# Cross-attention: softmax from scores computed turned, with the row maxima as two contraction rows, and a ring of three

## What was changed

The scores are computed twice. The first time they are computed as before, but only for their row maxima, and 24 heads ahead. The maxima of a batch (112x16) are transposed by TensorE, split in a high and a low part, stored to DRAM and loaded as rows 96 and 97 of the packed queries; the packed keys hold ones there. The second time the scores are computed turned (125 context rows by two heads of 112 queries, minus the maximum), so that ScalarE's exponential writes the probabilities where the values' matmul reads them. The padding of the values is 1 and not 0, so that the sums of the probabilities come out of the same matmul; VectorE shuffles them across partitions, takes the reciprocal of 128x448 numbers and multiplies. VectorE also adds the values' bias from PSUM. The values are weighed for eight heads at a time. Buffers of packed operands and transposed context are three, and the loops over batches are unrolled.

```diff
-    SCORES_AHEAD, TURN_AHEAD = 4, 2
+    MAX_ROWS = 2
+    RING = 3
+    SLOTS = GROUPS
+    HEADS_AHEAD = 24
+    BLOCK = PER_GROUP * T
+    UNITS_B = CC * GROUPS // 2
+    UNITS_Q = UNITS_B // QUADS
+    ST_BANKS = 3
...
-        def score_bank(h):
-            return psum[0:T, SCORE_BANK[h], 0:S]
+        def score_bank(n):
+            return psum[0:T, n % 2]
+        def turned_bank(u):
+            return psum[0:SK, 2 + u % ST_BANKS, 0:2 * BLOCK]
...
+        CTX0, CTX1, K0, K1, MAXT, XNT, QP = range(7)
+        LOW_OF = (K0, K1, MAXT, QP)
+        FIRST_BODY = -3
+        def item_batch(b, k):
+            return b + 1 if k == MAXT else b + 3
+        PROJECT_AT = 3
+        VALUES_AT = {5: 0, 6: 1, 7: 2}
+        def bodies(body):
+            for b in range(FIRST_BODY, B + 1):
+                body(b)
+        def heads_of(b, j):
+            first = H * b + HEADS_AHEAD + 2 * j
+            return [n for n in (first, first + 1) if 0 <= n < H * B]
...
+            def pass_max(r):
+                sp.wait_ge(low_ready, LOW_NO[r, MAXT] + 1)
+                if r >= 1:
+                    sp.wait_ge(turned_filled, UNITS_B * (r - 1) + 1)
+                sp.dma_start(m_dram.rearrange("s h t -> h s t"), m_parts[:].bitcast(F32)).then_inc(m_stored, 16)
+                sp.wait_ge(m_stored, 16 * (r + 1))
+                sp.dma_start(q_pack[PACK:PACK + MAX_ROWS, r % RING].rearrange("s g a t -> s (g a t)").bitcast(F32),
+                             m_dram.rearrange("s h t -> s (h t)")).then_inc(m_packed, 16)
+            def body(b):
+                if is_batch(b + 2):
+                    load_packs(b + 2)
+                if is_batch(b + 3):
+                    store_ctxT(b + 3)
+                if is_batch(b + 5):
+                    load_ctx(b + 5)
+                if is_batch(b + 3):
+                    store_k(b + 3)
+                if is_batch(b + 1):
+                    pass_max(b + 1)
+                if is_batch(b + 3):
+                    store_q(b + 3)
+            bodies(body)
...
+            def exp_unit(b, u):
+                n = UNITS_B * b + u
+                act.wait_ge(turned_filled, n + 1)
+                wait(act, pv_done, n // UNITS_Q - QUADS + 1)
+                act.activation(probsT[:, n // UNITS_Q % QUADS, n % UNITS_Q], turned_bank(n), ACT.Exp).then_inc(exp_ready, 1)
+            def body(b):
+                for j in range(SLOTS):
+                    if item_of(b, j - 1):
+                        if b == FIRST_BODY and j - 1 == K0:
+                            scale_queries()
+                        copy_item(item_batch(b, j - 1), j - 1)
+                    if is_batch(b):
+                        for u in ((3 * j - 1) // 2, (3 * j + 1) // 2) if j % 2 else (3 * j // 2,):
+                            exp_unit(b, u)
+            bodies(body)
...
-            def invert_denom(b, p):
-                wait(dve, probs_ready, H * (b + 1))
...
+            def row_max(n):
+                r, h = n // H, n % H
+                if h == 0 and r >= 2:
+                    dve.wait_ge(prep_filled, ITEM_NO[r - 2, MAXT] + 1)
+                dve.wait_ge(scores_ready, n + 1)
+                dve.tensor_reduce(neg_max[:, r % 2, h:h + 1], score_bank(n)[:, 0:S], AX, ALU.max, negate=True).then_inc(rowmax_ready, 1)
+            def add_bv(r, c):
+                dve.wait_ge(v_filled, CC * r + c + 1)
+                wait(dve, pv_done, QUADS * (r - 1))
+                dve.tensor_tensor(v_sb[:, r % 2, c, :, 0:DH], psum[0:SK, VALUE_BANK, 0:D].rearrange("s (h d) -> s h d", h=H),
+                                  bv_rows[:].rearrange("s (h d) -> s h d", h=H), ALU.add).then_inc(v_ready, 1)
...
             def norm_attn(b):
-                wait(dve, pv_done, PV_GROUPS * (b + 1))
-                wait(dve, inv_copied, b + 1)
+                out = psum[:, OUT_BANK, 0:OUT_TILES * T]
+                dve.wait_ge(pv_done, QUADS * (b + 1))
+                dve.stream_shuffle(denom[:], out, [DH + i % DH for i in range(HR)]).then_inc(norm_step, 1)
+                dve.wait_ge(norm_step, 2 * b + 1)
+                dve.reciprocal(inv_denom[:], denom[:]).then_inc(norm_step, 1)
+                dve.wait_ge(norm_step, 2 * b + 2)
                 wait(dve, wo_filled, b)
-                dve.tensor_tensor(attnT[:].rearrange("p g t -> p (g t)"), psum[:, OUT_BANK, 0:OUT_TILES * T], inv_rows[:].rearrange("p g t -> p (g t)"),
-                                  ALU.mult).then_inc(attn_normed, 1)
+                dve.tensor_tensor(attnT[:].rearrange("p g t -> p (g t)"), out, inv_denom[:], ALU.mult).then_inc(attn_normed, 1)
...
+            dve.wait_ge(q_scaled, 1)
+            dve.wait_ge(w_loaded, W_DMAS * 16)
+            dve.wait_ge(cleared, 2)
+            def body(b):
+                for j in range(SLOTS):
+                    if j == 0 and is_batch(b):
+                        add_bv(b, CC - 1)
+                    heads = heads_of(b, j)
+                    for n in heads[0:1]:
+                        row_max(n)
+                    if item_of(b, j - 1) and j - 1 in LOW_OF:
+                        low_part(item_batch(b, j - 1), j - 1)
+                    for n in heads[1:2]:
+                        row_max(n)
+                    if j == 1 and is_batch(b - 1):
                         norm_attn(b - 1)
+                    if j == PROJECT_AT + 1 and is_batch(b - 1):
                         add_residual(b - 1)
+                    if j == PROJECT_AT + 2 and is_batch(b - 1):
+                        dve.wait_ge(x1_ready, b)
                         ln_next.tile_stats(dve, x_all, b - 1)
+                    if j - 1 in VALUES_AT and is_batch(b + 1):
+                        add_bv(b + 1, VALUES_AT[j - 1])
+            bodies(body)
...
+            def scores(n):
+                r, h = n // H, n % H
                 if h == 0:
-                    pe.wait_ge(packed[p], 8 * PACK_DMAS * (b - p) + 16 * PACK_DMAS)
-                wait(pe, probs_ready, H * b + h - LAST_USE[h] + 1)
-                pe.matmul(psum[0:T, SCORE_BANK[h], 0:SE], q_pack[:, p, h // PER_GROUP, h % PER_GROUP], k_pack[:, p, h // PER_GROUP],
+                    pe.wait_ge(packed[r % RING], 16 * PACK_DMAS * (r // RING + 1))
+                wait(pe, rowmax_ready, n - 1)
+                pe.matmul(score_bank(n)[:, 0:SE], q_pack[0:PACK, r % RING, h // PER_GROUP, h % PER_GROUP], k_pack[0:PACK, r % RING, h // PER_GROUP],
                           start=True, stop=True).then_inc(scores_ready, 1)
-            def probs_transposed(b, p, h):
-                wait(pe, probs_ready, H * b + h + 1)
-                wait_probsT_copied(pe, b, h - 2)
-                for c in range(CC):
-                    ins = pe.transpose(probsT_bank(h)[:, c * T:(c + 1) * T], probs[:, h % 4, c * SK:(c + 1) * SK], ident[0:T, 0:T])
-                ins.then_inc(probsT_ready, 1)
-            def weigh_values(b, p, first):
-                wait(pe, act_copied, len(ACT_COPIES) * b + sum(h < first + PER_TILE for h in ACT_COPIES))
-                wait(pe, dve_copied, len(DVE_COPIES) * b + sum(h < first + PER_TILE for h in DVE_COPIES))
-                if first == 0:
+            def turned_scores(b, blk):
+                n = UNITS_B * b + blk // 2
+                g, c = blk // CC, blk % CC
+                rows = slice(0, PACK + MAX_ROWS)
+                if blk == 0:
+                    pe.wait_ge(m_packed, 16 * (b + 1))
+                if blk % 2 == 0:
+                    wait(pe, exp_ready, n - ST_BANKS + 1)
+                ins = pe.matmul(turned_bank(n)[:, blk % 2 * BLOCK:(blk % 2 + 1) * BLOCK], k_pack[rows, b % RING, g, c * SK:(c + 1) * SK],
+                                q_pack[rows, b % RING, g].rearrange("p a t -> p (a t)"), start=True, stop=True)
+                if blk % 2:
+                    ins.then_inc(turned_filled, 1)
+            def weigh_values(b, quad):
+                pe.wait_ge(exp_ready, UNITS_B * b + UNITS_Q * (quad + 1))
+                if quad == 0:
                     wait(pe, attn_normed, b)
-                    wait(pe, v_ready, CC * (b + 1))
-                g = first // PER_TILE
+                    pe.wait_ge(v_ready, CC * (b + 1))
...
+            def body(b):
+                if b == FIRST_BODY + 2:
+                    pe.wait_ge(w_loaded, W_DMAS * 16)
+                for j in range(SLOTS):
+                    heads = heads_of(b, j)
+                    for n in heads[0:1]:
+                        scores(n)
+                    if is_batch(b):
+                        turned_scores(b, CC * j)
+                        turned_scores(b, CC * j + 1)
+                    for n in heads[1:2]:
+                        scores(n)
+                    if is_batch(b):
+                        turned_scores(b, CC * j + 2)
+                    if item_of(b, j):
+                        fill_item(item_batch(b, j), j)
+                    if j == PROJECT_AT and is_batch(b - 1):
                         project(b - 1)
```

(183 more changed lines are left out.)

257 lines of the change are left out of this document (63 added, 194 removed).

## The program it belongs to

```python
Q = (q @ Wq + b_q).reshape(B, Tq, H, DH)      # q = layernorm(x), (16, 112, 256)
K = (k @ Wk + b_k).reshape(B, Tk, H, DH)      # k = v = ctx_1024, (16, 375, 256)
V = (v @ Wv + b_v).reshape(B, Tk, H, DH)
scores = jnp.einsum('bthd,bshd->bhts', Q, K) / jnp.sqrt(jnp.float32(DH))
P = jax.nn.softmax(scores, axis=-1)
out = jnp.einsum('bhts,bshd->bthd', P, V).reshape(B, Tq, D)
return out @ Wo + b_o
```

## Where the time went without the edit

| | |
|---|---|
| time, median of 3 | 1042.18 us (1042.17 to 1045.69) |
| profiled execution, its own time | 1042.25 us |
| span of the profile | 1040.4 us, granted clock 0.964 of full speed |
| busy in the span: PE / DVE / ACT / POOL | 86% / 56% / 43% / 29% |
| busy from 200 to 300 us: PE / DVE / ACT / POOL | 91.4 / 65.7 / 69.0 / 17.8 us of 100 |
| first score matmul of the attention | at 40.71 us |
| last matmul of the attention ends | at 416.8 us (414.82 + 1.98) |
| DMA share from 200 to 300 us | 0.53 |

### Its profile

How to read it: one execution, slowest core, us unless ns; L and a number is a source line. 1 busy time by engine, 2 the same in 40 slices (tenths; PEclk the granted TensorE clock), 3 DMA queues, 4 the chain that set the end, 5 groups by cost and what they waited for, 6 DMA issues and landing times. The chain is left out here.

```text
span 1040.4 us, 21260 instructions
## 1 busy us (share of the span) xinstructions
PE 897.1 (86%) x6459; PEld 690.4 (66%) x6459; DVE 586.6 (56%) x1488; ACT 433.5 (42%) x1389; POOL 296.9 (29%) x455
## 2 busy tenths in 40 slices
PE   3699999998899998759999999999618999999996
PEld 1477777777777776325365679999606777777774
DVE  2266666666666666488852113333225877878762
ACT  1376666776776766300101112222103444544452
POOL 6111112111111110200017200000045777776652
PEclk9999999999999999889999999999957999999998
DMA  7675554555556440877001006887732222222200
GB/s 180 171 165 140 147 136 126 141 139 132 148 145 142 122 100 2 329 267 172 1 7 35 24 6 219 277 274 253 260 86 73 65 85 73 77 68 83 67 5 14
DMA packets 103514, 128.92 MB, mean 124 GB/s; under 512 B 34666, under 2 KB 82188, under 8 KB 103344
## 3 DMA queue, kind: packets, MB, share of 16 engines
q1 hardware_dynamic: 99568, 122.90, 41.3%
q0 software_dynamic: 3072, 5.06, 1.9%
q10 hardware_dynamic: 816, 0.26, 0.1%
HBM read 91.12 MB, written 39.36 MB: 125 GB/s over the span
## 5 line engine op out<-in xcount | busy, mean ns | idle before, releaser
L445 DVE TENSOR_REDUCE neg_max<-psum 112x1 f32<-112x375 f32 x256 | 138.9, 544 | 109.6 <-PE psum L549 108.1
L369 ACT ACTIVATE probs<-psum,neg_max 112x375 f32<-112x375 f32 x256 | 148.6, 580 | 104.7 <-DVE neg_max L445 102.4
L556 PE MATMUL psum<-ident,probs 112*125 112x112 f32 x768 | 129.3, 277 | 14.3 <-ACT probsT L376 11.4
L556 PEld LDWEIGHTS psum<-ident,probs 112*125 112x125 f32 x768 | 115.3, 189 | 29.9 <-ACT probs L369 15.2
L549 PE MATMUL psum<-k_pack,q_pack 128*112 128x376 f32 x256 | 115.3, 451 | 3.0 <-DMA q_pack<-q_parts_dram 3.0
L1462 POOL TENSOR_TENSOR x_less<-x3n,bd_rows 112x256 f32<-112x256 f32 x128 | 95.5, 781 | 4.2 <-DVE x3n L1667 4.2
L303 POOL TENSOR_TENSOR v_sb<-v_sb,bv_rows 125x256 f32<-125x256 f32 x48 | 35.1, 731 | 207.1 <-ACT v_sb L361 207.1
L1425 POOL DMA_INDIRECT expert_rows<-expert_results,slot x32 | 33.9, 1058 | 185.6 <-issue 185.6
L451 DVE COPY probsT<-psum 125x336 f32<-125x336 f32 x160 | 79.8, 499 | 4.9 <-PE psum L556 4.7
L1537 ACT ACTIVATE diff<-diff 112x256 f32<-112x256 f32 x128 | 51.8, 407 | 72.3 <-DVE diff L1674 72.3
L861 ACT ACTIVATE gated<-psum_b 128x448 f32<-128x448 f32 x32 | 17.4, 544 | 146.4 <-PE psum_b L1182 146.4
(11 more groups left out here) (279 smaller groups left out, 1852.7 us busy)
## 6 DMA issues: line engine op xcount, KB each, us to landing
k_pack<-k_parts_dram SPq DMA_DIRECT2D x48, 375.0 KB, 5.7
k_parts_dram<-k_parts SPq DMA_DIRECT2D x16, 750.0 KB, 3.8
w1e<-in_L_ffn_ew SPq DMA_DIRECT2D x20, 512.0 KB, 4.2
w3e<-in_L_ffn_ew SPq DMA_DIRECT2D x20, 512.0 KB, 5.1
w2e<-in_L_ffn_ew SPq DMA_DIRECT2D x20, 512.0 KB, 5.9
ctx_sb<-in_ctx SPq DMA_DIRECT2D x16, 375.0 KB
ctxT_dram<-ctxT SPq DMA_DIRECT2D x16, 375.0 KB, 5.6
ctxT_c<-ctxT_dram SPq DMA_DIRECT2D x16, 375.0 KB, 3.1
```

Of the source, the lines that this page charges most:

```text
L369: act.activation(probs[:, h % 4], score_bank(h), ACT.Exp, bias=neg_max[:, p, h:h + 1], accum_out=denom[:, p, h:h + 1]).then_inc(probs_read ...
L445: dve.tensor_reduce(neg_max[:, p, h:h + 1], score_bank(h), AX, ALU.max, negate=True).then_inc(rowmax_ready, 1)
L556: ins = pe.transpose(probsT_bank(h)[:, c * T:(c + 1) * T], probs[:, h % 4, c * SK:(c + 1) * SK], ident[0:T, 0:T])
```

## On the chip

Change in run time: +6.5%.

The kernel after takes 1110.23 us (median of 4 runs, 1108.92 to 1111.04) against 1042.18 us: ratio 1.0646, 95% interval 1.0618 to 1.0675, so 68 us slower. The profiled execution has a span of 1108.3 us at a mean granted clock of 0.915; before it was 1040.4 us at 0.964. All of the loss lies in the attention: its last matmul ended at 416.8 us before and ends at 484.3 us now (480.51 + 3.75), 67.5 us later.

A forecast was written before the change was run, and what follows sets the result against it. TensorE was taken to bound the attention. A batch of 18 + 3.5 + 2 = 23.5 us against 23.2 us gave 0.3 x 13 = 4 us, with about 0 at the ends: 1046 us, between 1022 and 1066 us.

The forecast's parts named there:

- The reciprocal: In VectorE's serial block: 6.7 ns an element, an estimated 3.1 us for 448 elements; the block lasts about 4.5 us.
- TensorE's own work: TensorE's work in a batch of the attention, claimed to fall from about 20 to 18 us.
- the 24 turned scores: TensorE's 24 turned matmuls of 224 columns a batch, replacing 5.0 us of transposes, claimed to take 3.6 us.
- The wait for the banks: TensorE reaches slot 3, of a batch's eight parts, some 3.5 us before VectorE has freed one of two score banks.
- 18 + 3.5 + 2 = 23.5 us: Time of a batch after the change: TensorE's work, its wait for a score bank, and waits for queued low parts.
- 2 us of short waits: Low parts queued behind maxima (K0, K1, maxima) add about 2 us of waits to a batch.
- The ends: 24 heads of maxima before the first turned score cost some 12 us; lighter last batches give back most of it.
- The forecast's price of the batch before: A batch of the attention before the change: 23.2 us, from 621 transposes in 300 us, 48 a batch.
- The maxima's round trip through DRAM: Issued in slot 5 and wanted in the next slot 0, it may add to the batch; no size given.

## Review

### Why the prediction was wrong

The forecast was 1046 us (1022 to 1066), slower as the likeliest side; measured were 1110.23 us. The side was right, and so was the wait for the score banks. What the wait costs beyond its own length, the bias moved to VectorE and the late start were missed. That the side came out right is partly luck: the forecast's own 23.5 us a batch is just what a batch took before.

**Main cause.** VectorE turns the sums into inverses in one serial block of 4.3 us (shuffle 0.67, reciprocal of 448 columns 2.95, multiplication 0.62), ahead of the next row maxima. TensorE has two score banks and its program runs in order; it stands still for 2.7 us a batch and then runs about 7 us at half its clock, which costs another 2.5 us. With the reciprocal alone left out, the kernel took 1026.3 us, 84 us less than the kernel after and 16 us less than before the change; TensorE's wait for maxima was gone from the steady part and the clock stayed at 1.00. The second part of the loss is a start that is 26.7 us later. The kernel without the reciprocal has nearly all of it too, and makes up for it with shorter batches (21.8 us against 23.5 us before).

**The reciprocal: right.** It was priced at 6.7 ns an element from rows of 16 and of 1 element, 3.1 us for 448, and the block at 4.5 us. They took 2.95 and 4.3 us. The Trainium skill, "VectorE: DVE Perf Modes", section "First, the fixed hardware budget", says that a reciprocal is an iterated division with a repeat count of 8. At the 0.96 GHz that the Trainium skill gives in the same page's "Specifications" this makes an estimate of 3.7 us for 448 columns; the trace shows 2953 ns, and the measurement decides.

**TensorE's own work: nearly right, by two errors that cancel.** Forecast was a fall from about 20 to 18 us a batch. With filling matmuls put into the wait the period was 25.2 us; less the filling (3.3 us) and the waits left in that batch (0.75, 0.78, 0.36 and 1.41 us) this is 18.6 us. But before the change it was 21.3 us and not 20 (the period of 23.5 us less 2.2 us of waits, 18.9 us of them from 200 to 400 us), and the 24 turned scores, forecast at 3.6 us, cost 0.11 us each from start to start, 2.6 us in all. Here two of them, in the kernel after, lie between 257.72 and 257.94 us:

```profile
257.72 0.38 PE L500 MATMUL psum<-q_pack,k_pack 98*125 98x224 f32 x2
...
257.94 0.34 PE L488 MATMUL psum<-k_pack,q_pack 96*112 96x376 f32 x1
```

**The wait for the banks: right in kind, 3.5 us forecast, 2.7 us measured.** It is the time for which TensorE stands still until VectorE, behind its block, frees a score bank.

**The step that failed: what the wait costs.** The sum of a batch, "18 + 3.5 + 2 = 23.5 us", counted the wait once and priced all that follows it at full clock. The granted clock went from 1.00 to 0.50 behind the wait, and four matmuls for the keys took 2.84 us where four of the same shape ahead of it took 1.53 us. Eight useless matmuls in the wait held the clock at 1.00 and made the kernel 32 us faster (1078.3 us). Before the change TensorE's longest regular waits were about 1 us, and the clock stayed at 1.00 from 100 to 400 us, so its rows did not show this cost in the steady part.

**A term left out: the values' bias.** The change moved it to VectorE. The third of the values' matmuls in a batch now waits 1.4 us until VectorE has worked through its queue. The forecast's 2 us of short waits spoke only of low parts (the remainders that VectorE computes when fp32 numbers are split in two) and maxima. Such waits came to 1.5 us in one batch of the kernel after (0.35, 0.77 and 0.36 us); the profile names a low part for the first, and nothing for the other two, which by the program also stand behind a low part. With the bias back on ScalarE and GpSimd alone, the kernel took 1078.8 us, 31 us less than the kernel after: 2.5 us a batch, of which 1.4 us are this wait and the rest a shorter time at half clock.

**The ends: wrong, and over a third of the miss.** Forecast were 12 us at the start, mostly given back. The first batch's multiplication came 26.7 us later than before, the last three steps from batch to batch gave back 5.0 us, and the last projection at half clock cost 1.8 us: 23.5 us in place of about 0. The start is not the reciprocal's doing. With it left out, the first multiplication came at 98.5 us, only 1.6 us earlier. The delay arises ahead of it: 24 heads of scores precede the first turned score, which starts at 71.5 us, 27 us behind the first score (44.5 us). In that stretch TensorE's granted clock was 0.56 from 50 to 60 us, and from 60 to 70 us it was busy for 6.2 us of 10. No run isolated these, so their shares stay open.

**The forecast's price of the batch before was low too.** It compared 23.5 us with 23.2 us from a count of transposes; the period before, read from start to start, is 23.5 us, so its own sum made no loss at all there. The measured one is 27.3 us, 3.8 us a batch more. Own work 18.6, wait for the banks 2.7, half clock 2.9 (counted without the low-part waits in that stretch, which differ by 0.4 us between the kernels with and without the filling), short waits 1.5 and bias 1.4 us make 27.1 us of it.

**The maxima's round trip through DRAM: no cost.** No wait of TensorE from 200 to 400 us is put down to it.

**Amount of work against its place.** With the reciprocal cut in four pieces between the maxima and the projection a slot later, VectorE did the same work and the kernel took 1070.6 us, 40 us less. What was left was a wait of 1.9 us for a low part behind a piece, and in 7 of 12 batches half clock behind that.

### What to carry to other kernels

Work moved off TensorE can still slow it down, if it becomes one long instruction on an engine that also frees TensorE's PSUM banks: put the latency of such a block against the banks' depth, not its busy time against the engine's share. When the sum predicts a TensorE wait longer than any gap that the trace before has at full clock, add a term for matmuls at half clock behind it, as a range: the same wait had it in some batches and not in others. A long vector instruction can be cut and its pieces placed between the short ones that others wait for. Every other instruction that the change moves into that engine's queue, and who waits for it, has to be listed too, and the fill of a deeper pipeline priced by itself.

### What the hardware showed that was not expected

In the kernel after, a wait of 2.7 us was followed by about 7 us at half clock in every steady batch looked at, and its cost (2.5 us) is about as large as the wait itself. Waits of 1.0 to 1.4 us at other places in the same kernels were not followed by it. In between there is no fixed answer: with the reciprocal in pieces, a wait of 1.9 us was followed by half clock in 7 of 12 batches, and with the bias moved back, the same 2.7 us were followed by only about 3.4 us of it in three of four batches. And the reciprocal takes 2953 ns for 448 columns where a multiplication of the same shape takes 624 ns.
